# Expert weights: who rounds the second matrix and who makes its low part, and first weights in two halves

## The edit

The copy `w3raw` to `w3h` goes from VectorE to ScalarE, after the copy of `w12h`. The subtraction for `w3l` goes from GpSimd to VectorE, after that of `w12l`. GpSimd keeps only the transfers. The copy and the subtraction of `w12` are each made in two instructions of three row blocks (128 x 1536), and the up product waits for each half apart.

```diff
 # SyncE
-                    sp.wait_ge(s_fl, n - 1)
+                    sp.wait_ge(s_fl, n * 2 - 2)
 # GpSimd
                 gather(n + 2)
-                pool.wait_ge(s_f3h, n + 1)
-                nc.gpsimd.tensor_tensor(w3l[u][:], w3raw[u][:], w3h[u][:].bitcast(F32), ALU.subtract).then_inc(s_f3, 1)
 # ScalarE
-                nc.scalar.activation(w12h[u][:], w12raw[u][:], ACT.Copy).then_inc(s_fh, 1)
+                for c in (0, 3):
+                    nc.scalar.activation(w12h[u][:, c:c + 3], w12raw[u][:, c:c + 3], ACT.Copy).then_inc(s_fh, 1)
+
+            def expert_down_parts(n, u, i):
+                act.wait_ge(s_f3r[u], i * 16 + 16)
+                act.wait_ge(s_y, n + 1)
+                nc.scalar.activation(w3h[u][:], w3raw[u][:], ACT.Copy).then_inc(s_f3h, 1)
...
                 expert_hidden(n, u)
                 if parts:
                     expert_parts(n + 2, u, i + 1)
+                if rows:
+                    expert_down_parts(n + 1, 1 - u, i + 1 if u else i)
 # VectorE
-                dve.wait_ge(s_fh, n + 1)
-                nc.vector.tensor_tensor(w12l[u][:], w12raw[u][:], w12h[u][:].bitcast(F32), ALU.subtract).then_inc(s_fl, 1)
+                for c in (0, 3):
+                    dve.wait_ge(s_fh, n * 2 + c // 3 + 1)
+                    nc.vector.tensor_tensor(w12l[u][:, c:c + 3], w12raw[u][:, c:c + 3], w12h[u][:, c:c + 3].bitcast(F32), ALU.subtract).then_inc(s_fl, 1)
...
-            def expert_down_parts(n, u, i, used=True):
-                dve.wait_ge(s_f3r[u], i * 16 + 16)
-                if used:
-                    dve.wait_ge(s_y, n + 1)
-                nc.vector.tensor_copy(w3h[u][:], w3raw[u][:]).then_inc(s_f3h, 1)
+            def expert_down_parts(n, u):
+                dve.wait_ge(s_f3h, n + 1)
+                nc.vector.tensor_tensor(w3l[u][:], w3raw[u][:], w3h[u][:].bitcast(F32), ALU.subtract).then_inc(s_f3, 1)
...
                 expert_hidden(n)
-                if rows:
-                    expert_down_parts(n + 1, 1 - u, i + 1 if u else i)
                 if parts:
                     expert_parts(n + 2, u)
+                if rows:
+                    expert_down_parts(n + 1, 1 - u)
 # TensorE
-                pe.wait_ge(s_fl, n + 1)
                 for k in range(K):
+                    if k % 3 == 0:
+                        pe.wait_ge(s_fl, n * 2 + k // 3 + 1)
```

More of the change, by code:

```diff
@@ L704, in _ @@
             for n in range(SB):
-                u = n % 2
                 gather(n + 2)
-                pool.wait_ge(s_f3h, n + 1)
-                nc.gpsimd.tensor_tensor(w3l[u][:], w3raw[u][:], w3h[u][:].bitcast(F32), ALU.subtract).then_inc(s_f3, 1)
             for i in range(2):
@@ L1008, in _ @@
             expert_parts(1, 1, 0)
+            expert_down_parts(0, 0, 0)
             expert(0, 0)
@@ L1012, in _ @@
             expert_parts(2, 0, 1)
+            expert_down_parts(1, 1, 0)
             expert_turn(1, 1, 0)
@@ L1471, in expert_hidden, with expert_turn @@
                                         ALU.subtract).then_inc(s_hl, 1)
-            def expert_down_parts(n, u, i, used=True):
-                dve.wait_ge(s_f3r[u], i * 16 + 16)
-                if used:
-                    dve.wait_ge(s_y, n + 1)
-                nc.vector.tensor_copy(w3h[u][:], w3raw[u][:]).then_inc(s_f3h, 1)
-            def expert_turn(n, u, i, rows=True, parts=True):
+            def expert_down_parts(n, u):
+                dve.wait_ge(s_f3h, n + 1)
+                nc.vector.tensor_tensor(w3l[u][:], w3raw[u][:], w3h[u][:].bitcast(F32), ALU.subtract).then_inc(s_f3, 1)
+            def expert_turn(n, u, rows=True, parts=True):
                 expert_gate(n)
@@ L1483, in expert_turn @@
                 expert_hidden(n)
-                if rows:
-                    expert_down_parts(n + 1, 1 - u, i + 1 if u else i)
                 if parts:
                     expert_parts(n + 2, u)
+                if rows:
+                    expert_down_parts(n + 1, 1 - u)
             expert_parts(0, 0)
-            expert_down_parts(0, 0, 0, used=False)
             rows_parts(0, 0)
             expert_parts(1, 1)
+            expert_down_parts(0, 0)
             with dve.Fori(0, SB // 2 - 1) as i:
                 for u in range(2):
[L1495 to L1498, removed]
+                    expert_turn(i * 2 + u, u)
+            expert_turn(SB - 3, 0)
+            expert_turn(SB - 2, 1, parts=False)
+            expert_turn(SB - 1, 0, rows=False, parts=False)
             for b in range(BLK):
```

## The computation

```python
x = x + _L0_ffn_ref(_layernorm(x, axis=-1)[None], router_w, router_b, w1, w2, w3)[0]

# in _L0_ffn_ref; w1, w2: (8, 768, 256), w3: (8, 256, 768), float32
route = jax.nn.softmax(hidden_states @ router_w + router_b, axis=2)
max_prob = jnp.max(route, axis=2).reshape(-1, 1)
max_ind = jnp.argmax(route, axis=2).reshape(-1)
for e in range(N_EXPERTS):
    mask = (max_ind == e)[:, None]
    xe = jnp.where(mask, x, 0.0)
    oe = jax.nn.silu(xe @ w1[e]) * (xe @ w2[e]) @ w3[e]
    out = out + jnp.where(mask, oe, 0.0)
out = out.astype(jnp.bfloat16) * max_prob
```

## The kernel as it stood

| | before |
|---|---|
| median of three runs | 1361.55 us (1361.08 to 1364.64) |
| profiled execution, its own time | 1362.36 us |
| its span in the trace | 1360.6 us |
| busy in the span: TensorE, VectorE, ScalarE, GpSimd | 1178.5, 748.3, 545.0, 198.2 us |
| expert stage: first and last `w12l` subtraction start | 1146.16 and 1304.01 us |
| `w12l` on VectorE, 17 of them | 90.4 us, 5316 ns each |
| `w3l` on GpSimd, 17 of them | 59.4 us, 3493 ns each |
| `w3h` on VectorE, 17 of them | 16.2 us, 951 ns each |

### One profiled run, no edit

The page is one execution under the profiler, slowest core; times in us unless marked ns, Lnnn a source line. Parts: engine busy times, 40 slices in busy tenths (PEclk is TensorE's granted clock), DMA queues, the critical chain, the costliest instruction groups (busy, mean ns, idle before and its releaser), DMA issues.

```text
span 1360.6 us, 20621 instructions
## 1 busy us (share of the span) xinstructions
PE 1178.5 (87%) x6888; PEld 978.0 (72%) x6888; DVE 748.3 (55%) x1318; ACT 545.0 (40%) x1151; POOL 198.2 (15%) x86
## 2 busy tenths in 40 slices
PE   2599999999999989989799997999899994878770
PEld 1487878787878876656378886888899993667560
DVE  5845363535353458888956764121244545877852
ACT  1233343434343538888845231122322222454530
POOL 1002020202020020000012210000000002666733
PEclk9999999999999989999999998999899995999985
DMA  6241010101000201120313110131201115888836
GB/s 162 99 163 36 0 35 0 35 0 35 0 0 0 69 29 64 44 79 28 114 43 111 60 38 23 59 92 47 82 9 68 49 52 182 296 289 302 291 113 175
DMA packets 87547, 114.73 MB, mean 84 GB/s; under 512 B 5550, under 2 KB 74740, under 8 KB 87241
## 3 DMA queue, kind: packets, MB, share of 16 engines
q1 hardware_dynamic: 80993, 94.29, 21.2%
q10 hardware_dynamic: 3544, 11.19, 2.1%
q0 software_dynamic: 2960, 8.62, 2.0%
HBM read 91.53 MB, written 22.54 MB: 84 GB/s over the span
## 4 chain that ended last, share of the span: by engine, by line
PE 76%; DVE 9%; issue 5%; ACT 5%; DMA 2%; SPq 1%; POOL 1%; ACTq 1%; DVEq 0%; POOLq 0%
PE PS L1555 15%; PE PS L1780 10%; PE PS L1818 9%; PE PS L1798 9%; PE PS L1761 5%; PE PS L1743 5%; PE PS L1632 4%; PE PS L1879 3%; PE PS L1582 3%; PE PS L1605 2%; PE PS L1622 2%; ACT w12h L966 2%; DVE w12l L1455 2%; DVE qbias L1278 1%; PE PS L1834 1%
## 5 line engine op out<-in xcount | busy, mean ns | idle before, releaser
L1555 PE MATMUL PS<-XTh,wh 128*128 128x512 f32 (+1 forms) x324 | 120.7, 373 | 3.3 <-DVE wl L1131 3.3
L1366 DVE TENSOR_SCALAR ohk<-plus,ekey 128x500 bf16<-128x500 f16 x350 | 107.7, 346 | 27.8 <-PE PS L1761 18.9
L1555 PE MATMUL PS<-XTh,wl 128*128 128x512 f32 (+1 forms) x324 | 119.3, 368 | 0.0
L1555 PE MATMUL PS<-XTl,wh 128*128 128x512 f32 (+1 forms) x324 | 119.3, 368 | 0.0
L1455 DVE TENSOR_TENSOR w12l<-w12raw,w12h 128x3072 fp32r<-128x3072 f32 x17 | 90.4, 5316 | 22.2 <-ACT w12h L966 22.2
L699 POOL DMA_INDIRECT xg<-xn_scratch,tok x17 | 47.7, 2806 | 364.8 <-DVE tok L1198 347.1
L1761 PE MATMUL PS<-ohk,ohl 128*128 128x500 bf16 x350 | 85.6, 380 | 10.9 <-DVE ohk L1366 5.9
L1818 PE MATMUL PS<-w2h,hth 128*125 128x384 f32 x240 | 83.2, 347 | 4.8 <-DVE htl L1413 4.8
L1818 PE MATMUL PS<-w2l,hth 128*125 128x384 f32 x240 | 82.1, 342 | 0.0
L1818 PE MATMUL PS<-w2h,htl 128*125 128x384 f32 x240 | 82.0, 342 | 0.0
L902 ACT ACTIVATE ohl<-dist,ones 128x128 bf16<-128x128 bf16 x200 | 69.7, 393 | 21.8 <-PE PS L1761 20.5
(11 more groups left out here) (314 smaller groups left out, 2854.7 us busy)
## 6 DMA issues: line engine op xcount, KB each, us to landing
w12raw<-in_L_ffn_w_dram SPq DMA_DIRECT2D x34, 768.0 KB, 7.2
w3raw<-in_L_ffn_w_dram SPq DMA_DIRECT2D x17, 768.0 KB, 8.7
w1raw<-in_L_gnn_W_dram SPq DMA_DIRECT2D x12, 384.0 KB, 3.8
w2raw<-in_L_gnn_W_dram SPq DMA_DIRECT2D x8, 576.0 KB, 5.1
xt_scratch<-XTh ACTq DMA_DIRECT2D x1, 3750.0 KB, 12.5
xt_scratch<-XTl ACTq DMA_DIRECT2D x1, 3750.0 KB, 21.1
res_scratch<-rows SPq DMA_DIRECT2D x10, 375.0 KB
msg<-in_x_dram SPq DMA_DIRECT2D x6, 625.0 KB
```

The costliest lines, as they stand in the source:

```text
L1366: nc.vector.tensor_scalar(ohk[:, u, :], plus[:, 0:BLK * DB], ekey[:, bass.ds(tile + u, 1)], float(-BLK * DB * b), ALU.subtract, ALU.is_equ ...
L1555: ins = nc.tensor.matmul(where[:, 0:c1 - c0], w[:, n, k, :], xt[:, k, c0:c1], start=(k == 0 and w is wh and xt is XTh), stop=(k == K - 1 a ...
```

## A guess before measuring

VectorE was taken to set the 9.95 us turn and transfers to limit it next, at 8.75 us; 9.0 us expected, 0.95 us less over 16 turns, 15 us: 1361.5 - 15 = 1346.5, predicted 1347 us, range 1340 to 1356.

## Timing with the edit

Faster: a run takes 1.6% less time than it did.

The changed kernel takes 1339.09 us (median of four runs, 1337.91 to 1342.94) against 1362.12 us before (median of four runs, 1361.08 to 1364.64). The ratio is 0.9835, 95% interval 0.9816 to 0.9854.

A forecast was written before the change was run, and what follows sets the result against it.

The forecast's parts named there:

- VectorE stands still while GpSimd subtracts, 2.0 us a turn: Expert stage: VectorE all but halts during GpSimd's `w3l`; `w12l` usually takes 5.4 us, so removing GpSimd's subtraction frees some 2.0 us.
- The copy of `w3h` takes its 0.95 us off VectorE, and the halves shorten the wait for ScalarE's copy by 0.6 us: Expert stage, VectorE: the `w3h` copy leaves (0.95 us), and halving the `w12h` copy shortens its wait by 0.6 us.
- The 1.7 us for `w3l`: Expert stage: the `w3l` subtraction, half the size of `w12l`, comes to VectorE and adds 1.7 us a turn.
- The transfers can't let a turn be under 8.75 us, so 9.0: Expert stage: 2.95 MB a turn at the fullest window's 337 GB/s can't go under 8.75 us; 9.0 us expected.
- VectorE sets the turn, which falls by 1.9 us to 8.0 us: Expert stage: VectorE sets the 9.95 us turn; its own turn falls by 1.9 us to about 8.0 us.
- TensorE is busy 8.3 us a turn, partly at a lowered clock: Expert stage: TensorE is busy 8.3 us a turn, partly at a lowered clock.
- ScalarE would hold the gate back while it waits for `w3raw`: Expert stage rival: in-order ScalarE waits for late `w3raw`, delaying the next gate 0.4 us a turn, 1368 us; slower by over 0.3%: 0.05.
- ScalarE's load: Expert stage: ScalarE gets 1.4 us more, from 5.2 to 6.6 us busy a turn, some 7.5 us with transfer issue.

## Looking back

### Why the prediction was wrong

The direction was right, the size was not: 15 us were forecast and 23.0 us measured, 1339.09 us against a range that began at 1340. The step that failed is the floor under a turn that the transfers were said to set: 8.75 us, so 9.0 was forecast, and 8.51 was measured.

The main cause of the gain is that the chain which sets the pace became shorter. It runs from `hid` (VectorE's product of gate and up value) over the up product, the down product and the output copy to the copy of `w12h`, the subtraction for `w12l` and `hid` again, spans two turns, and fell from 20.3 to 17.2 us. It fell for two reasons. VectorE's `w12l` no longer stands still behind GpSimd's subtraction (5.4 us down to 3.4), and TensorE's up product no longer runs partly at a lowered clock (6.0 us down to 4.4). Moving only the copy of `w3h` from VectorE to ScalarE, with GpSimd still subtracting, took 1338.38 us against 1360.77: `w12l` took 3.36 us and the up product 4.44. So that one move brings both. That the order in which the two subtractions start decides who stands still is shown; why the clock came back is not.

**VectorE stands still while GpSimd subtracts, 2.0 us a turn: right in what it saw, wrong in what it credited.** `w12l` took 5.4 us before and 3.43 us after. With GpSimd still subtracting, but second, it took 3.36 us, and the transfers ran faster than before, so it was GpSimd ahead of it that had slowed it. But taking the subtraction off GpSimd was not what paid. With it off GpSimd and the copy and subtraction of `w12` in one piece the kernel took 1361.48 us, no gain at all. With it on GpSimd and the rest of the change in place the kernel took 1327.3 us, 12 us faster than the change. What matters is which of the two starts first: before, GpSimd started 0.6 to 1.3 us ahead of VectorE in all turns but the first two, and VectorE lost 2.0 us or more; with the `w3h` copy behind the `w12h` copy on ScalarE, VectorE started 1.4 us ahead, lost nothing, and GpSimd took 5.29 us instead of 3.5, where nobody waited. The change bought an end of the conflict for 1.75 us of VectorE a turn that it need not have paid.

The Trainium skill, "GPSIMD Engine Reference", section Specifications, says that GpSimd shares its SBUF interfaces with VectorE and contends with VectorE instructions that have two SBUF inputs. The trace agrees: `w12l`, with two such inputs, was slowed, and `xgl` (the low part of the rows), which reads one of its inputs from PSUM, took 1.02 us beside GpSimd's subtraction and 1.01 without it. That the one which comes first keeps going is shown here by the 3.36 us of `w12l` when it came first, beside 5.29 us of GpSimd's.

**The copy of `w3h` takes its 0.95 us off VectorE, and the halves shorten the wait for ScalarE's copy by 0.6 us: mis-sized.** The two were added as if the one did not touch the other. With the copy of `w3h` gone, VectorE comes earlier to the same end of ScalarE's copy of `w12h`: without the halves its wait grew from 1.37 to 2.23 us, so 0.86 of the 0.95 us came back as waiting. The halves then cut the wait by 1.3 us, to 0.95. Together that is 1.4 us a turn where 1.55 were added up. The 1.7 us for `w3l` were right: 1.75. Alone the halves brought nothing (1364.61 us against 1361.38), since `w12l` then started together with GpSimd's subtraction and took 6.7 us. Within the change they carried all of the gain: without them the kernel was at 1361.48 us. With `w3l` behind `w12l` on VectorE, the wait for the copy, the subtraction and `w3l` follow each other on the chain; the 1.3 us of wait alone would give some 9 us over 14 turns, as it comes once in two turns. The rest is the up product, 6.9 us instead of 4.4, once in two turns as well: some 2.5 x 7 = 17 us. This estimate adds up to 26 us, of which 22 were measured.

**The transfers can't let a turn be under 8.75 us, so 9.0: this is the step that failed.** It took the fullest window, 337 GB/s, for a ceiling. After the change 337 to 350 GB/s flowed from 1180 to 1280 us and a turn took 8.51 us, and with `w3l` on GpSimd up to 384 GB/s flowed at a turn of 7.81 us. With seven eighths of the second weights' traffic left out, 250 GB/s in one window and at most 279, a turn stayed at 8.50 us. A DMA share near 1.0 was no sign that the transfers set the pace. Without that floor the sum of VectorE's turn, 8.0 us, would have been the next bound, some 31 us of gain over 16 turns; the measured turn lies between.

**VectorE sets the turn, which falls by 1.9 us to 8.0 us: near as a count, not as the period.** Before, VectorE was busy for 8.0 us of a turn of 9.95 and waited 1.4 us for ScalarE's copy, 9.4 us together; the rest was waiting for `hidh` (the high part of the hidden values), up to 1.6 us in every second turn. After, it was 6.8 us busy and waited 0.95 us, 7.7 us together, and then 0.3 to 1.5 us for `hidh`, which hangs on the down product and the output copy. The period is half the chain of two turns, 8.6 us, not the sum of one engine's work.

**TensorE is busy 8.3 us a turn, partly at a lowered clock: the term was read and left out of the sum.** It was taken as a load, and not as something that the change could give back. The up product in the chain fell from 6.0 to 4.4 us, 1.6 of the 3.1 us of two turns. Behind the first turn six up products ran so before and none did after the change: 9.6 us in all, somewhat under half of what the expert stage gained. Had the clock not come back, two turns would have taken 17.2 + 1.6 = 18.8 us and the gain been 0.55 us a turn, some 9 us by this estimate. So the forecast of 15 us was as near as it was because two errors went against each other: a floor that did not exist, and a clock that was not counted on.

The granted clock was 0.75 over the up product before, a mean of stretches at either level, and 1.00 in all windows from 1160 to 1300 us after. In front of the six slow products TensorE had stood idle for 1.15 to 2.70 us before the turning of the hidden values, and for 2.80 us where the change had no halves and the product took 6.9 us; after the change the idle times there are under 1 us from 1180 us on. It is not a strict order: in the trace before, an idle time of 2.73 us at 1261 us and three of 1.15 to 1.30 us were followed by a product at full clock. The Trainium skill, "TensorE: Matmul & The Clock Gate", section What's actually happening, says that the lowered state is the default and that activity releases it, between 1.2 and 2.4 GHz. The trace agrees on the two levels: the matmuls of the up product stand 0.43 us apart at the lower one and 0.23 us at the higher one, a ratio of 1.9. That the idle time is the cause was only argued: ten matmuls put in to fill it landed in the other turns, and that kernel took 1368.82 us against 1360.77.

**ScalarE would hold the gate back while it waits for `w3raw`: did not come.** In no profiled execution with the copy of `w3h` on ScalarE did that copy wait for its data. ScalarE's load rose as forecast, from 5.2 to 6.5 us a turn against the 6.6 that had been added up.

### What to carry to other kernels

When two instructions that get in each other's way run on two engines, look in the trace at which starts first. Here the second one stood still, so it was enough to make the one off the chain come second, instead of moving its work. When work leaves an engine that then waits for another one, count what comes back as waiting. Sum a turn along the chain that comes round, across engines and over two turns if need be, and put the matmuls at a lowered clock on that chain into the sum as something that can come back. Take the fullest window of transfers for what was asked, not for what can be had, unless something waits for them.

### What the runs showed that was not expected

- The order of starting decides who pays. GpSimd ahead by 1.3 us: `w12l` 5.4 us, `w3l` 3.5. VectorE ahead by 1.4 us: `w12l` 3.36 us, `w3l` 5.29. VectorE ahead by 2.8 us: `w12l` 3.43 us, `w3l` 3.99. Started together: 6.7 us for the two halves of `w12l`, and 3.49 or 5.10 us for `w3l`.
- A share of 0.98 to 1.04 of the DMA engines went with anything from 337 to 384 GB/s. Nor did the rate tell when data came late: with only the `w3h` copy moved the copy of `w12h` waited 0.63 and 0.33 us for its data, near windows of 352 and 347 GB/s, and with the whole change, at 350 GB/s, it did not wait.
- One copy, 0.95 us on VectorE and 1.5 us on ScalarE, moved from the one to the other, was worth 22 us over 17 turns.
